# A mixture of eight experts as one list of eleven full chunks of inner rows

### Which function is being tuned?

```python
B, S, H = hidden_states.shape
flat = hidden_states.reshape(-1, H)
T = flat.shape[0]
logits = flat @ gate_w.T
probs = jax.nn.softmax(logits, axis=-1)
routing_weights, selected_experts = jax.lax.top_k(probs, TOP_K)
gu = jnp.einsum('th,eoh->teo', flat, gate_up_proj)
gate, up = jnp.split(gu, 2, axis=-1)
act = jax.nn.silu(gate) * up
expert_out = jnp.einsum('tei,ehi->teh', act, down_proj)
cw = jnp.zeros((T, N_EXPERTS), dtype=flat.dtype)
cw = cw.at[jnp.arange(T)[:, None], selected_experts].add(routing_weights)
out = jnp.einsum('te,teh->th', cw, expert_out)
```

### Which lines change?

The 8 x 176 = 1408 inner rows of all experts are taken as one list and cut into eleven chunks of 128, so 22 units of one shape. A chunk may hold rows of two experts; the buffer of combine weights is then filled by one load for each of them. The gate, up and down weights of a chunk are laid out on the host as one contiguous block, loaded with one transfer into a ring of four slots. Everything is unrolled. Three gate-ups go ahead of the transposes of the combine weights, a fourth behind them, and from there each step does the gate-up of unit k and the down of unit k-4. The split of a chunk's weights is done in one piece every second unit instead of a part beside each unit.

```diff
-class Experts:
...
-def mixture(nc, c, name, ex, gate, gate_loaded, gu_dram, down_dram, combine_dram, routing):
...
-L0_EXPERTS = Experts(8, 8, 176, 4)
-L2_EXPERTS = Experts(8, 10, 640, 5)
-RING_WORDS = DC * 2 * L2_EXPERTS.inter + len(L2_EXPERTS.chunks) * D
-MIX_WORDS = 4608
+MIX_WORDS = 512
+
+
+L0E, L0INTER = 8, 176
+L0CHUNKS = L0E * L0INTER // P
+CHUNK_WORDS = 2 * DC * P + D
 
 
 def layer0_experts(nc, c):
-    mixture(nc, c, "l0f", L0_EXPERTS, c.l0_gate, c.l0_gate_loaded, c.dram["l0_gu"],
-            c.dram["l0_down"], c.combine_dram[0:8], SoftmaxRouting())
+
...
+    SLOT, COMBINE_SLOT = 4, 3
+    chunk_loaded = [c.sem(f"{name}_chunk_loaded{i}") for i in range(SLOT)]
+    combine_loaded = [c.sem(f"{name}_combine_loaded{i}") for i in range(COMBINE_SLOT)]
...
+    ring = c.part_sb("ring", [P, SLOT, CHUNK_WORDS])
+    weight_parts = c.part_sb("weight_parts", [P, 2, SLOT, CHUNK_WORDS], F32R)
+    combine_b = c.part_sb("combine_b", [P, COMBINE_SLOT, TOK])
+    x_parts = c.part_sb("x_parts", [P, 2, DC, TOK], F32R)
+    silu = c.part_sb("silu", [P, 2, 512])
+    PRODUCTS = 4
+    product = c.part_sb("product", [P, PRODUCTS, 512])
+    hidden = c.part_sb("hidden", [P, 2, 512])
+    hidden_parts = c.part_sb("hidden_parts", [P, 2, 2, 512], F32R)
+
+    GUW = 2 * DC * P
+    UNITS = 2 * L0CHUNKS
+    EARLY = 2
+    part = lambda ch, a: weight_parts[:, a, ch % SLOT, :]
+    gu_part = lambda ch, a: part(ch, a)[:, 0:GUW].rearrange("p (k m n) -> p k m n", k=DC, m=2)
+
+    Y = bank[4:8]
+    GU = lambda k: bank[4:6] if k == EARLY else bank[2 * (k % 2):2 * (k % 2) + 2]
+    TURNED = bank[6:8]
+
+
+    def owners(ch):
+        row = ch * P
+        while row < ch * P + P:
+            e = row // L0INTER
+            end = min((e + 1) * L0INTER, ch * P + P)
+            yield e, row - ch * P, end - ch * P
+            row = end
+
+    combine_dmas = lambda ch: sum(len(list(owners(n))) for n in range(ch % COMBINE_SLOT, ch + 1, COMBINE_SLOT))
+
+    with nc.Block() as block:
+
+        @block.sync
+        def _(sp):
+
+            def load_chunk(ch):
+                if ch >= SLOT:
+                    sp.wait_ge(s["weights_split"], 2 * (ch - SLOT) + 2)
+                sp.dma_start(ring[:, ch % SLOT, :], c.dram["l0_chunks"][ch])\
+                    .then_inc(chunk_loaded[ch % SLOT], 16)
+
+            def load_combine(ch):
+                if ch >= COMBINE_SLOT:
+                    sp.wait_ge(s["hidden_ready"], 2 * (ch - COMBINE_SLOT) + 2)
+                for e, first, end in owners(ch):
+                    sp.dma_start(combine_b[first:end, ch % COMBINE_SLOT, :],
+                                 c.combine_dram[e].unsqueeze(0).to_broadcast([end - first, TOK]))\
+                        .then_inc(combine_loaded[ch % COMBINE_SLOT], 16)
+
+            AHEAD = 2
+            for ch in range(SLOT + AHEAD):
+                load_chunk(ch)
+            sp.wait_ge(s["combineT_ready"], 2)
+            sp.dma_start(c.combine_dram, combineT).then_inc(s["combine_stored"], 16)
+            sp.wait_ge(s["combine_stored"], 16)
+            for ch in range(L0CHUNKS):
+                load_combine(ch)
+                if ch + SLOT >= SLOT + AHEAD and ch + SLOT < L0CHUNKS:
+                    load_chunk(ch + SLOT)
+
+        @block.tensor
+        def _(pe):
+            f.tensor(pe)
...
+            def gate_up(k):
+                ch, half = k // 2, k % 2
+                if half == 0:
+                    pe.wait_ge(s["weights_split"], 2 * ch + 1)
+                if k == 1:
+                    pe.wait_ge(s["exp_wanted"], 1)
+                if k > EARLY:
+                    pe.wait_ge(s["act_times_up"], k - 1)
+                for m in range(2):
+                    steps = [(kk, a, b) for kk in range(DC) for a, b in PASSES]
+                    for j, (kk, a, b) in enumerate(steps):
+                        last = pe.matmul(GU(k)[m][:, :], gu_part(ch, a)[:, kk, m, :],
+                                         x_parts[:, b, kk, half * 512:(half + 1) * 512],
+                                         start=(j == 0), stop=(j == len(steps) - 1))
+                last.then_inc(s["gate_up_done"], 1)
+
+            def down(k):
+                ch, half = k // 2, k % 2
+                pe.wait_ge(s["weights_split"], 2 * ch + 2)
+                pe.wait_ge(s["hidden_split"], k + 1)
+                for q in range(4):
+                    t = 4 * half + q
+                    for a, b in PASSES:
+                        last = pe.matmul(Y[t // 2][:, (t % 2) * D:(t % 2 + 1) * D],
+                                         hidden_parts[:, a, k % 2, q * P:(q + 1) * P],
+                                         part(ch, b)[:, GUW:CHUNK_WORDS], start=False, stop=False,
+                                         skip_group_check=True)
+                last.then_inc(s["down_done"], 1)
+
+            pe.wait_ge(s["x_split"], NT // 2)
+            for k in range(EARLY + 1):
+                gate_up(k)
+            pe.wait_ge(s["combine_ready"], 1)
+            for t in range(NT):
+                last = pe.transpose(TURNED[t // 4][0:E, (t % 4) * P:(t % 4 + 1) * P], combine[:, t, :], c.ident)
+            last.then_inc(s["combine_turned"], 1)
+            gate_up(EARLY + 1)
+            pe.wait_ge(s["act_times_up"], EARLY + 1)
+            pe.wait_ge(s["combineT_ready"], 2)
+            for q in range(4):
+                pe.matmul(Y[q][:, :], c.zerob[:, 0:P], c.zerob[:, :], start=True, stop=False,
+                          skip_group_check=True)
+            for k in range(EARLY + 2, UNITS):
+                gate_up(k)
+                down(k - EARLY - 2)
+            for k in range(UNITS - EARLY - 2, UNITS):
+                down(k)
+
+        @block.scalar
+        def _(act):
...
+            def high_weights(ch):
+                act.wait_ge(chunk_loaded[ch % SLOT], 16 * (ch // SLOT) + 16)
+                if ch >= SLOT:
+                    act.wait_ge(s["down_done"], 2 * (ch - SLOT) + 2)
+                act.activation(part(ch, 0)[:, 0:GUW], ring[:, ch % SLOT, 0:GUW], ACT.Copy)\
+                    .then_inc(s["weights_high"], 1)
+                act.activation(part(ch, 0)[:, GUW:CHUNK_WORDS], ring[:, ch % SLOT, GUW:CHUNK_WORDS], ACT.Copy)\
+                    .then_inc(s["weights_high"], 1)
+
+            def silu_of(k):
+                act.wait_ge(s["gate_up_done"], k + 1)
+                if k >= 2:
+                    act.wait_ge(s["act_times_up"], k - 1)
+                act.activation(silu[:, k % 2, :], GU(k)[0][:, :], ACT.Silu).then_inc(s["silu_done"], 1)
+
+            def high_hidden(k):
+                act.wait_ge(s["hidden_ready"], k + 1)
+                if k >= 2:
+                    act.wait_ge(s["down_done"], k - 1)
+                act.activation(hidden_parts[:, 0, k % 2, :], hidden[:, k % 2, :], ACT.Copy)\
+                    .then_inc(s["hidden_high"], 1)
+
+            high_weights(0)
+            high_weights(1)
+            routing.scalar(act, s["exp_wanted"], s["exp_done"], probs)
+            for k in range(EARLY + 1):
+                silu_of(k)
+            act.wait_ge(s["combine_turned"], 1)
+            for h in range(2):
+                act.activation(combineT[:, h * 512:(h + 1) * 512], TURNED[h][0:E, :], ACT.Copy)\
+                    .then_inc(s["combineT_ready"], 1)
+            high_weights(2)
+            high_weights(3)
+            for k in range(EARLY + 1, UNITS):
+                silu_of(k)
+                high_hidden(k - EARLY - 1)
+                ch, half = divmod(k - EARLY - 4, 2)
+                if half == 0 and 0 <= ch < L0CHUNKS - SLOT:
+                    high_weights(ch + SLOT)
+            for k in range(UNITS - EARLY - 1, UNITS):
+                high_hidden(k)
+
+        @block.vector
+        def _(dve):
...
+            def low_weights(ch):
+                for half, cols in enumerate((slice(0, GUW), slice(GUW, CHUNK_WORDS))):
+                    dve.wait_ge(s["weights_high"], 2 * ch + half + 1)
+                    dve.tensor_tensor(part(ch, 1)[:, cols], ring[:, ch % SLOT, cols],
+                                      as_f32(part(ch, 0)[:, cols]), ALU.subtract)\
+                        .then_inc(s["weights_split"], 1)
+
+            low_weights(0)
+            low_weights(1)
...
+            def product_of(k):
+                dve.wait_ge(s["silu_done"], k + 1)
+                if k >= PRODUCTS:
+                    dve.wait_ge(s["hidden_ready"], k - PRODUCTS + 1)
+                dve.tensor_tensor(product[:, k % PRODUCTS, :], GU(k)[1][:, :], silu[:, k % 2, :],
+                                  ALU.mult).then_inc(s["act_times_up"], 1)
+
+            def hidden_of(k):
+                ch, half = k // 2, k % 2
+                if half == 0:
+                    dve.wait_ge(combine_loaded[ch % COMBINE_SLOT], 16 * combine_dmas(ch))
+                dve.wait_ge(s["act_times_up"], k + 1)
+                if k >= 2:
+                    dve.wait_ge(s["hidden_split"], k - 1)
```

(122 more changed lines are left out.)

272 lines of the change are left out of this document (removed).

### What does the profiler show before the change?

How to read it: one execution, slowest core, us unless ns; L and a number is a source line. 1 busy time by engine, 2 the same in 40 slices (tenths; PEclk the granted TensorE clock), 3 DMA queues, 4 the chain that set the end, 5 groups by cost and what they waited for, 6 DMA issues and landing times. The chain is left out here.

```text
span 1685.6 us, 24791 instructions
## 1 busy us (share of the span) xinstructions
PE 1371.5 (81%) x8069; PEld 1022.8 (61%) x8103; DVE 853.6 (51%) x2049; ACT 682.7 (40%) x1655; POOL 253.3 (15%) x624
## 2 busy tenths in 40 slices
PE   5477669997888595567667999999479999999967
PEld 3355456776354583344446876665368877888756
DVE  6477755554758655788975432122232233322234
ACT  4477723332522342566753322222233433333323
POOL 0000000000025300000000531222014343332110
PEclk9798879997979697778877999999589999999988
DMA  8211102110000000311107811221500000000000
GB/s 285 88 52 53 45 26 85 56 38 0 1 1 1 1 1 6 116 42 49 46 17 207 316 39 32 38 35 25 184 1 1 1 1 1 0 0 1 1 0 25
DMA packets 44640, 80.76 MB, mean 48 GB/s; under 512 B 10888, under 2 KB 26120, under 8 KB 43024
## 3 DMA queue, kind: packets, MB, share of 16 engines
q1 hardware_dynamic: 39968, 74.59, 13.1%
q0 software_dynamic: 4592, 5.13, 2.0%
HBM read 62.99 MB, written 16.72 MB: 47 GB/s over the span
## 5 line engine op out<-in xcount | busy, mean ns | idle before, releaser
L357 PE MATMUL bank<-ident,layer_attention_work 128*128 128x128 f32 x640 | 148.5, 339 | 84.4 <-DVE layer_attention_work L476 53.9
L357 PEld LDWEIGHTS bank<-ident,layer_attention_work 128*128 128x128 f32 x640 | 83.2, 165 | 148.4 <-ACT layer_attention_work L420 70.4
L470 DVE TENSOR_REDUCE layer_attention_work<-bank 128x1 f32<-128x128 f32 (+3 forms) x256 | 125.0, 488 | 49.9 <-PE bank L350 44.7
L430 ACT ACTIVATE layer_attention_work<-bank 128x128 f16<-128x128 f32 (+3 forms) x256 | 112.0, 437 | 94.5 <-PE bank L367 93.4
L420 ACT ACTIVATE layer_attention_work<-bank,layer_attention_work 128x128 f32<-128x128 f32 (+3 forms) x256 | 134.3, 525 | 25.7 <-DVE layer_attention_work L470 25.1
L2511 PEld LDWEIGHTS bank<-layer_attention_kv,layer_attention_probs 128*128 128x128 f32 x1024 | 133.1, 191 | 16.3 <-issue 5.3
L2560 ACT ACTIVATE layer_attention_probs<-bank 128x512 f32<-128x512 f32 x128 | 76.5, 597 | 158.8 <-PE bank L2500 156.2
L2511 PE MATMUL bank<-layer_attention_kv,layer_attention_probs 128*128 128x129 f32 x1024 | 135.6, 275 | 2.1 <-DVE layer_attention_o_tok L2617 1.8
L2500 PE MATMUL bank<-layer_attention_qT,layer_attention_kT 128*128 128x512 f32 x384 | 129.8, 446 | 1.4 <-DVE layer_attention_kT L2603 1.4
L476 DVE TENSOR_TENSOR layer_attention_work<-bank,layer_attention_work 128x128 f16<-128x128 f32 (+3 forms) x256 | 123.1, 481 | 5.6 <-ACT layer_attention_work L430 4.0
L347 PE MATMUL bank<-layer_attention_big 128*128 128x128 bf16 (+3 forms) x224 | 71.4, 319 | 42.4 <-DMA layer_attention_big<-qk_parts 42.4
(11 more groups left out here) (362 smaller groups left out, 2647.4 us busy)
## 6 DMA issues: line engine op xcount, KB each, us to landing
layer_experts_experts<-in_l_routed SPq DMA_DIRECT2D x8, 1920.0 KB
layer_attention_big<-qk_parts SPq DMA_DIRECT2D x128, 96.0 KB
qk_parts<-layer_attention_big SPq DMA_DIRECT2D x8, 768.0 KB, 7.7
layer_attention_big<-qk_parts SPq DMA_DIRECT2D x64, 64.0 KB
layer_experts_combine_b<-combine_weights SPq DMA_DIRECT2D x8, 512.0 KB, 4.2
layer_experts_ring<-in_l_shared SPq DMA_DIRECT2D x10, 384.0 KB, 5.0
sorted_rows<-zerob SPq DMA_DIRECT2D x1, 2944.0 KB, 13.8
layer_experts_rows<-sorted_rows SPq DMA_DIRECT2D x23, 128.0 KB, 2.0
```

What stands on the lines that cost most here:

```text
L357: last = pe.transpose(T_BANKS[k % 2][:, m * P:(m + 1) * P], probs[:, k % 2, m * P:(m + 1) * P], c.ident)
L430: act.activation(hi[:, k % 2, 0:n], T_BANKS[k % 2][:, 0:n], ACT.Copy)\
L470: dve.tensor_reduce(negmax[:, at], S, AX.X, ALU.max, negate=True)\
```

### What were the times without the change?

| what | value |
|---|---|
| time, median of 3 (lowest to highest) | 1680.18 us (1679.86 to 1684.52) |
| profiled execution: time, span | 1687.32 us, 1685.6 us |
| granted TensorE clock over the span, share of full speed | 0.893 |
| TensorE busy over the span | 1371.5 us (81%) |
| this mixture: first weight load asked for | 237.28 us |
| this mixture: first gate-up matmul; last down matmul ends | 251.43 us; 398.41 us |
| combine weights: store asked for; first product with them starts | 258.17 us; 264.14 us |
| last wait of TensorE at its start | 2.28 us, until 266.27, for VectorE's hidden_parts |
| TensorE busy from 270 to 395 us, granted clock | 125.0 of 125 us, 1.00 |

### What happened to the run time?

New time over old: 0.976, so faster.

| | before | after |
|---|---|---|
| median (lowest to highest) of 4 | 1682.35 us (1679.86 to 1685.70) | 1641.22 us (1639.75 to 1648.07) |
| profiled execution: time, span | 1687.32, 1685.6 us | 1639.75, 1638.0 us |
| ratio, 95% interval | | 0.976 (0.973 to 0.980) |
| front: span's start to the mixture's first normalisation | 240.3 us | 236.8 us |
| mixture: from there to the next part's first normalisation | 165.2 us | 129.2 us |

What follows compares the result with a forecast made beforehand. TensorE was taken as the limit, never idle between about 270 and 395 us. 1680.2 - 46 + 10, with 1 us for the start, gave 1645 us; predicted 1644 us, 8 times in 10 between 1636 and 1653.

Steps and rivals of the forecast that it cites:

- Units removed: Mixture's TensorE matmuls: 32 units of 4.37 us (140 us) become 22 of 4.28 us (94 us), 46 us less.
- Stalls at the weight split: Low half of hidden rows behind a chunk's weight split, every second unit: some 0.9 us stall, seven times, 6 us.
- The end: Mixture's end: four units of hidden rows pass at 2.1 us each beside only 1.44 us of matmul, about 4 us more.
- The start: Mixture's start near equal, 1 us allowed: three early gate-ups hide waits, but combine weights come about 5 us later.
- The strongest way to the other side: Vector chain limits all 22 units, stalls of two microseconds and more take back 46 us: about 1688 us; slower 0.02.

### Why was the prediction right, and where its terms were off?

The forecast was 1644 us (1636 to 1653), faster, and the measured median is 1641.22 us. The main cause is that the mixture is bound by TensorE (before, it was busy for 125.0 of the 125 us from 270 to 395), and its 1408 inner rows are now 22 units of matmuls instead of 32. (A unit is a chunk of up to 128 inner rows for half of the tokens: 12 gate-up matmuls and 12 down matmuls, the down pass.) The number that shows it: with the experts padded with zeros so that the new order has 32 units again, the kernel took 1685.87 us, against 1679.17 us for the kernel before on the same chip. The whole gain is gone then, and the new order alone is even 6.7 us slower. The mechanism was forecast, and so was its size within 2 us. That the total came out so near is in part luck, in the order units, stalls, end, start: the forecast's terms, -46 + 6 + 4 + 1 = -35 us, stand against -47.9 + 7.1 + 3.4 + 1.4 = -36.0 us in the traces, and the misses of the four terms partly cancel. Two steps of its arithmetic are loose besides: the sum gave 1645 us and the forecast says 1644, and the 1688 us of the opposite case is more than stalls of 2 us in all units would give (1645 - 6 + 46 = 1685 us).

**Units removed: 46 us forecast, 48 us in the traces.** The forecast was 32 units of 4.37 us less 22 full ones of 4.28. Before, four units take 17.49 us, so 32 take 139.9. After, a unit takes 4.18 us where nothing waits (273.69 to 277.87 us from one down pass to the next): 139.9 - 92.0 = 47.9 us. The size of a full unit was taken from a gate-up that a 48-row down pass followed; there 2.84 us pass from start to start, and between two 128-row down passes it is 2.74 us (303.22 to 305.96 in the kernel after). A down pass of 48 rows takes 1.61 us from start to start in the kernel before, one of 128 rows 1.43 us (305.96 to 307.40 after takes 1.44). TensorE before:

```profile
309.83 1.68 PE L736 MATMUL bank<-yer_experts_weight_parts,yer_experts_hidden_parts 48*128 48x256 f32 x12
311.44 3.04 PE L723 MATMUL bank<-layer_experts_x_parts,yer_experts_weight_parts 128*128 128x512 f32 x12
```

So units with 48 rows cost slightly more than full ones, not less. The Trainium skill, "TensorE: Matmul & The Clock Gate", section "Why this matters for your kernels", says that a single matmul with a short contraction takes the time of a full one, and its section "LDWEIGHTS (loading the stationary operand)" that a weight load goes by columns and not by rows. On the weight loads the trace agrees: those of the down matmuls took 185 ns with 48 rows and 189 ns with 128, and those of the gate-up 122 ns with 48 columns and 194 ns with 128. On the matmuls it agrees nearly: one down matmul is shown as 287 ns with 48 rows and 283 ns with 128, but from start to start twelve of them took 1.61 and 1.43 us.

**Stalls at the weight split: 6 us forecast, 7.1 us measured.** It was said that the low half of the hidden rows would stand behind a chunk's weight split on every second unit and stall the down pass by 0.9 us, seven times. It did so seven times: two units take 9.37 us instead of 8.36, 1.01 us each time. Of that 0.77 us is shown as a wait. The chain from the end of a gate-up to the down pass that needs its work was forecast as 5.1 us with the split in it, and took 5.11. With the split of a chunk's weights moved ahead of silu and product on both engines these seven waits were gone, the mixture took 123.8 us instead of 130.7, and the kernel 1632.65 us instead of 1639.31.

**The end: 4 us forecast, 3.4 us measured.** In the kernel after, the five down passes behind the last gate-up need 11.3 us, where the matmuls alone are 5 x 1.43 = 7.15 us. The timeline of TensorE shows how the down passes then come at the pace of VectorE and ScalarE, 1.99 us apart:

```profile
344.86 2.91 PE L678 MATMUL bank<-layer_experts_x_parts,yer_experts_weight_parts 128*128 128x512 f32 x12
347.61 1.59 PE L690 MATMUL bank<-yer_experts_weight_parts,yer_experts_hidden_parts 128*128 128x256 f32 x12
351.26 1.66 PE L690 MATMUL bank<-yer_experts_weight_parts,yer_experts_hidden_parts 128*128 128x256 f32 x12 [2.06 <-DVE yer_experts_hidden_parts L816]
353.25 1.66 PE L690 MATMUL bank<-yer_experts_weight_parts,yer_experts_hidden_parts 128*128 128x256 f32 x12 [0.33 <-DVE yer_experts_hidden_parts L816]
355.24 1.66 PE L690 MATMUL bank<-yer_experts_weight_parts,yer_experts_hidden_parts 128*128 128x256 f32 x12 [0.33 <-DVE yer_experts_hidden_parts L816]
357.24 1.67 PE L690 MATMUL bank<-yer_experts_weight_parts,yer_experts_hidden_parts 128*128 128x256 f32 x12 [0.33 <-DVE yer_experts_hidden_parts L816]
```

The loss there is 11.3 - 7.15 = 4.15 us, near the 4 us of the forecast, and the pace of 2.1 us was close. But the terms that the forecast names, four units at 2.1 us with 1.44 us of matmuls beside each, give only 2.6 us. The larger part is the first step (3.65 us from 347.61 to 351.26, with a wait of 2.06 us), when the chain from the last gate-up's end has to be gone through with one down pass beside it. The 4 us were also counted as all new. Before, the end had a small loss of its own:

```profile
390.22 2.92 PE L723 MATMUL bank<-layer_experts_x_parts,yer_experts_weight_parts 128*48 128x512 f32 x12
392.98 3.22 PE L736 MATMUL bank<-yer_experts_weight_parts,yer_experts_hidden_parts 128*128 128x256 f32 x24
396.64 1.77 PE L736 MATMUL bank<-yer_experts_weight_parts,yer_experts_hidden_parts 48*128 48x256 f32 x12 [0.45 <-DVE yer_experts_hidden_parts L850]
```

From the end of the last gate-up (392.98) to 398.41 us it took 5.4 us for three down passes, one of 128 rows and two of 48, whose matmuls take 1.43 + 2 x 1.61 = 4.65 us (the line with x24 holds two passes). The difference is 4.15 - 0.8 = 3.4 us.

**The start: 1 us forecast, 1.4 us measured.** It is what the sum leaves over: -47.9 + 7.1 + 3.4 + 1.4 = -36.0. The combine weights (the router's weight of each expert for each token) reach VectorE about 5 us later in the mixture, as forecast: their first product starts 28.8 us behind the first normalisation (265.65 - 236.82), before 23.8 us (264.14 - 240.31). Two more gate-ups (5.5 us) are done by the first down pass, so this alone costs nothing. What the forecast lacked was the clock. The timeline and the busy time by stretches of the kernel after:

```profile
265.65 0.69 DVE L810 TENSOR_TENSOR layer_experts_hidden<-layer_experts_product,layer_experts_combine_b 128x512 f32<-128x512 f32 x1 [3.17 <-DMA layer_experts_combine_b<-combine_weights]
...
267.87 2.16 PE L690 MATMUL bank<-yer_experts_weight_parts,yer_experts_hidden_parts 128*128 128x256 f32 x12 [3.21 <-DVE yer_experts_hidden_parts L816]
...
269.83 4.02 PE L678 MATMUL bank<-layer_experts_x_parts,yer_experts_weight_parts 128*128 128x512 f32 x12
...
273.69 1.60 PE L690 MATMUL bank<-yer_experts_weight_parts,yer_experts_hidden_parts 128*128 128x256 f32 x12
```

```profile
264.00:267.80 3.80, 0.66 (x3) 0.19 (x2) 1.46 (x3) 1.11 (x2) 0.00 (x0) 1.00 0.90 211
267.80:273.70 5.90, 5.83 (x25) 5.08 (x26) 1.81 (x3) 0.63 (x1) 0.00 (x0) 0.71 0.94 261
273.70:280.00 6.30, 6.30 (x41) 5.68 (x40) 3.27 (x5) 1.83 (x3) 0.00 (x0) 1.00 0.02 9
```

TensorE waited 3.21 us for the first hidden rows (VectorE itself waited until 265.65 for the transfer of the combine weights), and the granted clock fell to a mean of 0.71 in the stretch behind that wait, a mean of time at its two levels, 1.2 and 2.4 GHz. The down and the gate-up there take 273.69 - 267.87 = 5.82 us instead of 4.18: 1.6 us lost. That is all of the 1.4 us that the sum leaves, to within its rounding. Before, the wait at this place was 2.28 us and the clock stayed at 1.00.

**The strongest way to the other side** was that the vector chain would limit every unit. It did not come: on the units without a weight split the next down never waited, and with the split moved no unit did. The chain is as long as was thought (3.5 us from the end of a gate-up to the low half of the hidden rows, against 3.6 forecast), and the 4.18 us of a unit's matmuls cover it. The four units of lag are not what saves it: with the down pass two units behind, the kernel took 1638.71 us, units without a weight split took the same 4.18 us, and the wait at a split was the same 0.77 us.

**36 us or 41.** The terms give 1682.35 - 36.0 = 1646.3 us, and the median was 1641.22. In the traces the mixture is 36.0 us shorter, the attention ahead of it 3.5 us and the parts behind 8.1 us. In two more executions the kernel before took 235.3 and 237.2 us in front and 1270.1 and 1279.4 us behind, the changed kernel 236.0 to 236.8 and 1271.1 to 1272.0 us. So parts that nobody changed differ by ten microseconds between executions of one kernel. A gain of 36 us is a ratio of 0.979, inside both intervals (0.973 to 0.980 in each of the two comparisons). The remaining 4 to 5 us are of the size of this scatter. That they are nothing else was not shown: in all four kernels of the new order, the one with 32 units too, the median less the mixture of a trace is 2 to 6 us lower than in the kernel before. Why is open.

### What carries over to other kernels?

Where TensorE is the limit, count matmul passes and not rows: here a remainder of 48 rows cost as much as a full chunk of 128 and a little more, and remainders of several experts can be joined in one list if only the scaling by expert is made per row. When work is put in order on the helping engines, long work that nobody waits for (a weight split) belongs into the time in which the queue idles anyway, and not between two links of the chain that feeds TensorE; here the place alone was worth 6.9 us. And a loss at the end of a stage is to be counted against the loss that was there before.

### What did the runs show of the hardware that was not expected?

A wait in the middle of a stage can cost more than itself. Behind a wait of 3.21 us the granted clock was 0.71 on average over 5.9 us; in a kernel with one gate-up ahead of the transposes of the combine weights instead of three, behind a wait of 2.84 us, it was 0.50 and then 0.61, and a down and a gate-up took 7.0 us instead of 4.2. The other kernels of the new order fell likewise, behind waits of 2.83 to 3.11 us. In the kernel before, behind waits of 2.28, 2.06 and 2.17 us in its three executions, it stayed at 1.00 and the same pair took 4.3 us. The Trainium skill, "TensorE: Matmul & The Clock Gate", section "Why this matters for your kernels", advises against idle gaps between bursts of matmuls for this reason; the traces here agree.

A gate-up is also longer by what stands around it. In the kernel before it took 2.76 us from start to start between two 128-row down passes (390.22 to 392.98; in the kernel after 2.74 us), 2.84 us with a 48-row pass on one side (298.53 to 301.37 behind one, 306.99 to 309.83 ahead of one), and 2.97 us with one on both (311.44 to 314.41). The weight loads of the 48-row passes show a gap of 0.35 us just ahead of them that nothing released; why was not looked into.
